# Attention sums over differences of source and target rows, two units above each other

### What does this kernel compute?

```python
src2 = jnp.concatenate([src, loop]); dst2 = jnp.concatenate([dst, loop])   # every node has a loop to itself
alpha = a_src_n[src2] + a_dst_n[dst2] + a_edge
alpha = jnp.where(alpha >= 0, alpha, NEG_SLOPE * alpha)
ae = jnp.exp(alpha - segment_max(alpha, dst2)[dst2])
attn = ae / segment_sum(ae, dst2)[dst2]
agg = segment_sum(xw[src2] * attn[:, :, None], dst2)         # xw = x @ W, per head
proj = (agg.reshape(n, H * C) + bias) @ Wp + bp
h = x + elu(proj)                                             # then a layer norm over the 64 features
```

### Which lines change?

The sum over edges and loop is written as the target's own row plus weighted differences: since the weights add up to 1, agg = x_target + sum of attn * (x_source - x_target). The loops' weights are no longer needed, so four weight rows remain of eight, and `weight_rows` has 12 rows in place of 24.

Both units of a pair now stand above each other on 128 partitions: one `spread` per head serves both (`headsel` has 24 rows, 12 per unit), one `product` per head multiplies by `df`, and one `head_sum` per head uses `Mhead`, which holds the head's matrix twice on the diagonal of 128 x 128. `df` is made by two TensorE products per pair (`difference`, with `apart`, minus and plus the identity) and a ScalarE copy, one pair ahead. The own row enters as `own_part`, (mask - 1) * `xd`, non-zero at the last edge of a target only, and a fifth head sum with `Mblk`, the first of the pair. All sums have the opposite sign, which `elu_parts` turns back with scale -1.

`scale` and `add_scaled` move from the slot two after the products to the slot three after. `pD` takes the bank of `pR`, and `pR` shares that of `pH`. Two semaphores, `halfway` and `summed`, become one, `scanned`, counted twice per pair. In setup, six small transfers bring the rows for the new `headsel` into `XT`, and TensorE and VectorE wait for these too.

The core of the diff:

```diff
-    weight_rows = nc.dram_tensor("weight_rows", [24, EP], bf16, kind="Internal").ap()
+    weight_rows = nc.dram_tensor("weight_rows", [12, EP], bf16, kind="Internal").ap()
...
+                for s in range(2):
+                    for a in range(3):
+                        sp.dma_start(XT[12 * s + 4 * a:12 * s + 4 * a + 4, 0:H * 128],
+                                     p128[8 * a + 4 * s:8 * a + 4 * s + 4, P128["head"][0]:P128["head"][1]]).then_inc(s_prm, 16)
                 sp.dma_start(gix[:, :], gidx).then_inc(s_gix, 16)
...
-                pe.wait_ge(s_prm, 32)
+                pe.wait_ge(s_prm, 128)
...
+                nc.vector.memset(Mhead[:, :, :], 0.0)
...
-                nc.vector.tensor_copy(Mstack[:, :, :], bank[0][:, 0:H * F].rearrange("p (h f) -> p h f", h=H))
+                    half = slice(64 * s, 64 * s + 64)
+                    nc.vector.tensor_copy(Mhead[half, :, half], bank[0][half, 0:H * F].rearrange("p (h f) -> p h f", h=H))
...
-                nc.vector.tensor_tensor(weight[:, :, 0:4, :], val[:, :, 0:4, :], tmp[:, :, :, :], ALU.mult)
-                step(nc.vector.tensor_tensor(peak[:, :, :, :], loop[:, :, :, :], tmp[:, :, :, :], ALU.mult))
-                step(nc.vector.tensor_tensor(weight[:, :, 4:8, :], peak[:, :, :, :], spread(lasts[:, :, :], 4), ALU.mult))
+                step(nc.vector.tensor_tensor(weight[:, :, :, :], val[:, :, 0:4, :], tmp[:, :, :, :], ALU.mult))
...
-                    atleast(sp, summed, u.count(-1))
+                    atleast(sp, scanned, 2 * u.count(-1))
...
+                def spread(u, h):
+                    b = u.off % 2
+                    if h == 0:
+                        pe.wait_ge(w_loaded[b], u.halves(1) * 64)
+                    atleast(pe, z_made, u.count(0) * (H + 1) + (h - 1 if h < 2 else h))
+                    nc.tensor.matmul(pB[h % 2][:, :], headsel[:, h, :], wt[b][:, :], start=True, stop=True)\
+                        .then_inc(spread_made, 1)
+
+                def difference(u):
+                    atleast(pe, xd_copied, u.count(0))
+                    for s in range(2):
+                        last = nc.tensor.matmul(pD[64 * s:64 * s + 64, :], apart[:, :], XT[:, columns(u, s)], start=True, stop=True)
+                    last.then_inc(diff_made, 1)
+
+                def head_sum(u, n):
+                    b = u.off % 2
+                    if n == 0:
+                        atleast(pe, scanned, 2 * u.count(-1))
+                    pe.wait_ge(z_made, u.count(0) * (H + 1) + (n + 1))
+                    nc.tensor.matmul(pY[b][:, :], Mhead[:, n - 1, :] if n else Mblk[:, :], zb[n][:, :],
+                                     start=(n == 0), stop=(n == H)).then_inc(z_used, 1)
...
+                    act.wait_ge(diff_made, u.count(1))
+                    atleast(act, z_made, u.count(-1) * (H + 1))
+                    nc.scalar.activation(df[u.off % 2][:, :], pD[:, :], ACT.Copy).then_inc(xd_copied, 1)
...
+                def own_part(u):
+                    dve.wait_ge(w_loaded[u.off % 2], u.halves(1) * 64)
+                    dve.wait_ge(xd_copied, u.count(1))
+                    atleast(dve, z_used, u.count(-1) * (H + 1) + 1)
+                    nc.vector.scalar_tensor_tensor(zb[0][:, :], mask[u.off % 2][:, :], 1.0, xd[u.off % 4][:, :],
+                                                   ALU.subtract, ALU.mult).then_inc(z_made, 1)
+
+                def product(u, h):
+                    dve.wait_ge(spread_made, u.count(0) * H + (h + 1))
+                    atleast(dve, z_used, u.count(-1) * (H + 1) + (h + 2))
+                    nc.vector.tensor_tensor(zb[1 + h][:, :], pB[h % 2][:, :], df[u.off % 2][:, :], ALU.mult).then_inc(z_made, 1)
```

### What does the profiler show before the change?

One profiled execution on the slowest core, in us unless ns is written; L12 is line 12 of the kernel. 1 busy time (PEld: TensorE's weight loads), 2 busy tenths in 40 slices (PEclk: granted clock), 3 DMA queues, 4 the chain that ended last, 5 costly groups with the idle time before them and its releaser, 6 DMA issues. The chain is left out here.

```text
span 1992.3 us, 22589 instructions
## 1 busy us (share of the span) xinstructions
PE 1415.0 (71%) x5771; PEld 801.4 (40%) x5771; DVE 1475.4 (74%) x3112; ACT 820.7 (41%) x1870; POOL 1057.6 (53%) x1054
## 2 busy tenths in 40 slices
PE   6888888888887103888888862776767767767764
PEld 4555555555555000333333332663333333333332
DVE  2888888888888685788887862885766666657665
ACT  2777777777776000223222221552223222223232
POOL 3676667666666000055555563004756766666665
PEclk9999999999999556777777775998988887889887
DMA  2455555555556301011111110002112111112210
GB/s 78 151 176 180 169 176 184 164 175 175 177 168 141 96 0 35 19 41 43 43 42 41 41 38 16 4 3 63 42 43 45 46 46 46 46 41 53 47 38 16
DMA packets 163175, 156.87 MB, mean 79 GB/s; under 512 B 84789, under 2 KB 105404, under 8 KB 163049
## 3 DMA queue, kind: packets, MB, share of 16 engines
q1 hardware_dynamic: 131048, 125.34, 20.4%
q0 software_dynamic: 32000, 30.10, 7.6%
HBM read 71.30 MB, written 73.65 MB: 73 GB/s over the span
## 5 line engine op out<-in xcount | busy, mean ns | idle before, releaser
L428 POOL DMA_INDIRECT dense_pairs<-in_x_dram,gix x400 | 422.5, 1056 | 221.5 <-issue 118.0
L1438 POOL DMA_INDIRECT second_pairs<-x_table,gix x200 | 212.7, 1064 | 209.2 <-POOLq L1214 136.7
L1444 POOL DMA_INDIRECT out_dram<-second_orow,last_rows x200 | 209.2, 1046 | 138.9 <-DVE second_orow L1680 80.8
L454 PE MATMUL twin<-AC,dense_hb 128*128 128x256 f32 x784 | 201.5, 402 | 80.6 <-DVE dense_hb L606 44.2
L966 POOL DMA_INDIRECT x_table<-first_xr,first_stage x200 | 203.2, 1016 | 54.0 <-issue 53.7
L454 PEld LDWEIGHTS twin<-AC,dense_hb 128*128 128x128 f32 x784 | 146.0, 196 | 112.7 <-DVE dense_hb L606 51.0
L960 POOL COPY first_stage<-first_rows 128x4 int32<-128x4 int32 x50 | 9.9, 198 | 305.6 <-DVE first_xr L1160 176.3
L1007 PE MATMUL twin<-first_zb,Mstack 128*64 128x512 f32 x400 | 158.5, 885 | 0.0
L1593 DVE TENSOR_TENSOR_SCAN second_xe<-second_goes,second_xe,twin 64x512 f32<-64x512 bf16 x50 | 64.3, 1286 | 112.9 <-remote 64.9
L1091 DVE TENSOR_TENSOR first_zb<-twin,XT 128x512 f32<-128x512 f32 x200 | 130.5, 685 | 21.4 <-PE twin L999 13.6
L999 PE MATMUL twin<-first_wt,headsel 24*128 24x512 bf16 x200 | 72.5, 488 | 84.1 <-DMA first_mask<-mask_rows 37.8
(11 more groups left out here) (267 smaller groups left out, 3457.3 us busy)
## 6 DMA issues: line engine op xcount, KB each, us to landing
dense_rows<-in_x_dram SPq DMA_DIRECT2D x98, 256.0 KB
x_table<-dense_xr SPq DMA_DIRECT2D x98, 256.0 KB
out_dram<-dense_orow SPq DMA_DIRECT2D x98, 256.0 KB
XT<-dense_turned SPq DMA_DIRECT2D x50, 256.0 KB
dense_pairs<-in_x_dram,gix POOLq DMA_INDIRECT x400
target_rows<-first_xr SPq DMA_DIRECT2D x50, 128.0 KB
second_pairs<-target_rows SPq DMA_DIRECT2D x50, 128.0 KB
second_mask<-mask_rows SPq DMA_DIRECT2D x50, 128.0 KB
```

Of the source, the lines that this page charges most:

```text
L428: pool.indirect_dma_start(out=pairs[b][:, j % 4, F * (j // 4):F * (j // 4) + F], out_offset=None, in_=x, in_offset=bass.IndirectOffsetOnAx ...
L454: last = nc.tensor.matmul(pGC[b][:, j * 256:(j + 1) * 256], hb[b][:, j * 128:(j + 1) * 128], AC[:, :], start=True, stop=True)
L1438: pool.indirect_dma_start(out=pairs[u.off % 4][:, j, 0:F], out_offset=None, in_=x1, in_offset=bass.IndirectOffsetOnAxis(ap=gix[:, 8 * u.of ...
L1444: pool.indirect_dma_start(out=out, out_offset=bass.IndirectOffsetOnAxis(ap=last_rows[:, 4 * u.off + j:4 * u.off + j + 1], axis=0), in_=oro ...
```

### How long did it take before?

| | us |
|---|---|
| median of 3 runs (1989.47 to 2022.05) | 1993.29 |
| profiled execution | 1994.15 |
| its span, first to last instruction | 1992.3 |

### Faster or slower?

New time over old: 0.9513, so faster.

The changed kernel takes 1900.85 us (median of 10 runs, 1894.32 to 1910.25), the kernel before beside it on that chip 2000.97 us. The ratio is 0.9513, 95% interval [0.9488, 0.9538]: faster. The profiled execution took 1898.45 us with a span of 1896.7 us, against 1994.15 and 1992.3 before: 95.7 us less.

A forecast was written before the change was run, and what follows sets the result against it. VectorE's order of work, plus 2.6 us a slot waiting for TensorE, was taken to bound the first-layer stage. 1994.15 + 0.7 (setup) - 6.2 (weights) - 2.5 (stores, barrier) - 93 (first layer) = 1893 us; range 1872 to 1942.

The forecast's parts named there:

- The low end of the range: Whole kernel: 1872 us, from VectorE's slot of 11.6 us with the larger gain of the stores.
- T: Length of a first-layer slot, forecast 12.2 us against 16.0 before; the kernel's time is 1600 + 24 T.
- VectorE's slot: First-layer stage: VectorE's instructions one behind the other, three 0.60 us products fewer, 13.39 us down to 11.7.
- The wait ahead of line 1146: VectorE's wait for TensorE ahead of `scale`: 2.23 us a slot, to go because `scale` moves from u-2 to u-3.
- Product 2, 1.7 us early: New slot: spread 2 ready at 2.9 us, product 2 at 4.6; at the lower clock product 2 waits 1.4 us.
- TensorE's 10.1 us a slot: TensorE's work in a new slot at the upper level, hidden under VectorE; 20.2 us at the lower level.
- "little gained" rival: Wait moves from `scale` to product 2 and `add_eps`, T 14.7 to 18.1, 1953 to 2034 us; chance 0.09.
- The allowance of 0.5 us a slot: First-layer slot: 0.5 us added to the sum for stretches of TensorE at the lower clock, an estimate.
- The argument that the dense stage is "fuller": Against the rival of clock 0.71 (T 14.2, 1941 us, chance 0.17): the dense stage, fuller, has 0.97.
- Ramp and tail: First-layer stage around its 20 slots: 53 us to the first finish, then 53.3 + 8.5 us behind them.
- Weights stage: Stage ahead of the first layer: two lines gone, casts and subtractions halved, -6.2 us; stores and barrier -2.5.
- about 6: Sign that the prediction is right: the last cast of the weights stage comes about 6 us earlier.

The follow-up runs named there:

- the doubled centre: Kernel before with the move and the new order on TensorE, its centre matmul made twice: 1984.74 us, ratio 0.9935.
- the denser order: Changed kernel with VectorE's root steps put behind large instructions, spread over two slots: 1938.78 us, ratio 0.9692.

### Why was the prediction right, and where it missed?

**The time.** 1893 us was forecast against the 1994.15 us of the profiled execution; the profile after has 1898.45. The first stage was to be 359 us and is 363.7: the ramp is 1.9 us longer than forecast, the twenty slots together 1.8 shorter and the tail 4.8 longer. The later stages add 2.1, not forecast, and the earlier ones give 9.25 for a forecast of 8.0. That the slots came so near is partly luck, as the next parts show. The low end of the range was added up wrong: T = 11.6 with half of the stores' time gained is 1600 + 24 x 11.6 - 2.5 = 1876 us, not 1872.

**VectorE's slot: right in kind, 0.3 us short.** Forecast 11.7 us, measured 11.99. The products were right: 0.60 us each, by the run with three more. The missing part is the roots. From one start to the next their eight steps take 1.64 us in a usual slot; in the kernel before, without the waits between them, 1.37. These 0.27 us are nearly all of the 0.29. In the kernel before a root step often stood ahead of a large instruction, as here in its order of time (start, duration):

```profile
1035.21 0.17 DVE L133 TENSOR_TENSOR first_ta<-first_ta,first_v 128x16 f32<-128x16 f32 x1
1035.38 0.69 DVE L1117 TENSOR_TENSOR first_hb<-first_gb,first_xd 128x512 f32<-128x512 f32 x1
```

The step cost 0.17 us there. In the changed kernel the same line 133 at 1002.39 is followed by the step that needs its result, 0.30 us later. I took the small steps as "the same in all other parts"; they are the same instructions, but in a chain the next start waits for the result. The Trainium skill ("VectorE: DVE Perf Modes", the section on the TRN2 errata) says that an instruction pays a fixed latency however small its tile, so that many small ones pay it each time. The trace agrees in kind: 16 elements cost 0.09 to 0.30 us from start to start, where 512 cost 0.60; how much of it is paid depends here on what stands behind the step.

**The wait ahead of line 1146: the step that failed.** "The 2.23 us go" came true, but not for the reason given, that `scale` moves to u-3. The move alone makes the kernel slower (ratio 1.0186), and the change without it is as fast (0.9508). What removed the wait is the rest of the change, the new order with its four products, at the upper clock that came with it. I had looked through the new slot for late spreads, and found none, but did not ask what the old slot would do with the move alone; that would have shown the same product 0 waiting.

**Product 2, 1.7 us early: right.** It waits in no usual slot. The run without the move and with the pair twice shows the mechanism that the prediction named (spread 2 behind the difference), with 0.76 us once the 1.3 us of `scale` and `add_scaled` are gone and 0.86 us are added to TensorE.

**TensorE's 10.1 us a slot: 10.6.** Still hidden. The fear that changes of tiling drain it (the "little gained" rival) would have been 11.5 us; 10.6 leaves room for 0.5 us, and no run singles a loss out. The old slot's "some 8.5 us" was too low by its own rows: four pairs at 0.9, four times two spreads at 0.53 (1032.10 to 1032.63) and the same rest, 3.55, are 9.3, so TensorE got 0.8 us more to do and not 1.6. No term of the forecast time hangs on it.

**The clock.** Forecast above 0.9; it is 1.00 up to 1002 us and 0.91 from there to 1074 us, the start of the tail included. The allowance of 0.5 us a slot for stretches at the lower level was too large: mean minus usual slot is 12.11 - 11.99 = 0.12 us. So two misses, +0.29 and -0.38, nearly cancelled in T, 12.2 forecast and 12.11 measured: luck. The argument that the dense stage is "fuller" does not carry either, as its recorded busy time is 522.85 us of 662.5, 79%, against 284.05 of 320, 89%, in the stage at 0.71; the lower level itself lengthens that time. The Trainium skill ("TensorE: Matmul & The Clock Gate", Part 1) has activity release the lower clock, and here the trace agrees in so far as the clock rose from 0.71 to 1.00 when the idle stretches between the engines went. But the doubled centre shows that work added where the engines wait for each other in turn lifts it only to 0.80. My reading is that the end of this chain of waits brought the higher clock; no run separates the two.

**Loads, GpSimd, ScalarE.** The loads take 3.99 us for a forecast of 4.3, and the run with three buffers shows that they cost nothing. GpSimd waits 24.1 us for `xr` from 822 to 1074 us, 1.1 us a slot, for 1.5 forecast. VectorE never waits for ScalarE in the steady part.

**Ramp and tail.** The first finish ends 818.61 + 0.68 - 764.44 = 54.9 us into the stage, 53 forecast. The tail, from 1061.51 to 1128.16, is 66.65 us for 61.8 (53.3 + 8.5), the largest miss in a term of the sum: GpSimd waits 4.98 us for a late unit, which was not forecast. The forecast took it that the slots without products are short, but the clock is 0.50 to 0.51 from 1065 to 1100 us, and the last `scale` waits 6.38 us for its rows. From the last issue to the next stage it is 8.8 us (1119.32 to 1128.16), 8.5 forecast.

**Weights stage.** Forecast -6.2, measured 4.70 - 10.94 = -6.2: a cast starts the next instruction after 0.73 us instead of 1.26, a subtraction after 1.26 instead of 2.33. Stores and barrier gave 4.45 us; I took a quarter off, 2.5, and nearly half was right. Together that is -10.7 where the stage begins 9.25 us earlier, so the setup and the rest took 1.4 us more, 0.7 forecast. For the same reason the last cast came 4.3 us earlier (758.07 for 762.34) and not the "about 6" that was named as a sign.

### What carries over to other kernels?

Where an engine waits ahead of one instruction, moving that instruction also moves the time with which it covered the next wait; ask what then stands first behind the late result, and put an independent stretch of work as long as the late chain there. Small dependent steps cost less behind large instructions (0.7 to 0.8 us a slot here), but the order that gained this lost more to stalls whose start was not settled, so the whole stage has to be measured and not the best slot. Repeating a piece of one engine's work is a cheap way to see which engine bounds a slot and by how much.

### What did the runs show of the hardware?

Results of TensorE can be released well behind the ends that the trace records: in the usual slot ScalarE's square starts 0.05 us behind the centre's recorded end (990.54 + 1.12 to 991.71), in the long slot of the changed kernel 1.87 us, in the denser order 4.1 us, and the copy of the difference 7.2 us; in the tail of the changed kernel, at a clock of 0.50, the last `scale` starts 9.7 us behind its rows. In both long slots a later group of head sums is at the lower level (2.08 us). Recorded ends of matmuls are modelled, so what the engine did there is not known; in the last four of these places the wait has "remote" as its releaser.

With the difference made twice, at 0.86 us more TensorE work a slot, the profiled execution has no long slot and a clock of 1.00 throughout its steady part, and the time is the same within the intervals (0.9556 and 0.9513). The unmoved kernel, too, has three long slots without the second pair and none with it. That the added work did this is not shown: each is one execution, and the run with three more products on VectorE has no long slot either (longest 14.13 us, usual 13.77).

The upper level did not need a fuller TensorE here: with three more products on VectorE the clock was 1.00 for 143 us in which TensorE was busy 117.25.
